# Window attention kernel: v in the second slot with its copies behind the store, k in the third, q in two sections

**Profiler page.** How to read it: one execution, slowest core, us unless ns; L and a number is a source line. 1 busy time by engine, 2 the same in 40 slices (tenths; PEclk the granted TensorE clock), 3 DMA queues, 4 the chain that set the end, 5 groups by cost and what they waited for, 6 DMA issues and landing times. The chain is left out here.

```text
span 5807.1 us, 259520 instructions
## 1 busy us (share of the span) xinstructions
PE 5405.4 (93%) x103687; PEld 4312.7 (74%) x103687; DVE 4213.6 (73%) x8904; ACT 4118.9 (71%) x9010; POOL 3941.2 (68%) x2071
## 2 busy tenths in 40 slices
PE   7999999999999999999999999999999999799887
PEld 5777777777777777777777777777777777688776
DVE  5787887777887888888878888878887778233333
ACT  5777777777777777777777777777777777455554
POOL 5787887877887887888878888878887778100000
PEclk9999999999999999999999999999999999899999
DMA  3444444444444444444444444444444444799998
GB/s 105 145 151 146 151 151 149 150 145 144 151 151 145 153 149 150 151 150 153 149 146 151 149 153 152 151 150 149 151 153 146 144 148 146 285 415 415 398 369 324
DMA packets 533944, 1050.50 MB, mean 181 GB/s; under 512 B 89490, under 2 KB 291202, under 8 KB 533890
## 3 DMA queue, kind: packets, MB, share of 16 engines
q1 hardware_dynamic: 533890, 1049.75, 54.6%
HBM read 522.97 MB, written 314.70 MB: 144 GB/s over the span
## 5 line engine op out<-in xcount | busy, mean ns | idle before, releaser
L302 POOL TENSOR_TENSOR lg<-lg,mx 113x784 f32<-113x784 f32 x1024 | 1563.2, 1527 | 698.2 <-DVE mx L619 695.7
L613 DVE TENSOR_TENSOR lg<-s_bank,bias 113x784 f32<-113x784 f32 x1024 | 991.9, 969 | 737.6 <-PE s_bank L384 677.1
L470 ACT ACTIVATE pT<-p_bank 98x784 f32<-98x784 f32 x1024 | 844.1, 824 | 441.0 <-PE p_bank L368 432.0
L619 DVE TENSOR_REDUCE mx<-lg 113x16 f32<-113x784 f32 x1024 | 993.4, 970 | 56.9
L368 PE MATMUL p_bank<-identity,lg 113*98 113x113 f32 x8192 | 969.7, 261 | 3.6 <-ACT ou L482 2.1
L368 PEld LDWEIGHTS p_bank<-identity,lg 113*98 113x98 f32 x8192 | 842.8, 128 | 6.4 <-POOL lg L302 3.4
L275 POOL TENSOR_TENSOR rs<-tok_var,minus_half 112x14 f32<-112x14 f32 x261 | 676.3, 2591 | 225.7 <-DVE tok_var L571 215.7
L398 PE MATMUL p_bank<-pT,va 98*32 98x49 f32 x32768 | 574.3, 210 | 254.4 <-DMA va<-vv 250.9
L398 PEld LDWEIGHTS p_bank<-pT,va 98*32 98x32 f32 x32768 | 437.7, 110 | 404.6 <-issue 187.7
L290 POOL TENSOR_TENSOR acc<-acc,usq 112x896 f32<-112x896 f32 x256 | 728.4, 2845 | 0.0
L883 ACT ACTIVATE y<-bbank,c_col,a_col 128x256 f32<-128x256 f32 x816 | 460.3, 564 | 351.2 <-PE bbank L845 314.1
(11 more groups left out here) (107 smaller groups left out, 9438.7 us busy)
## 6 DMA issues: line engine op xcount, KB each, us to landing
xr<-x_rec SPq DMA_DIRECT2D x102, 2048.0 KB, 15.8
va<-vv SPq DMA_DIRECT2D x1024, 196.0 KB
x_rec<-rec SPq DMA_DIRECT2D x256, 784.0 KB, 4.4
xs<-in_x SPq DMA_DIRECT2D x256, 392.0 KB, 4.4
rec<-in_x SPq DMA_DIRECT2D x256, 392.0 KB, 4.4
rden<-rden_rows SPq DMA_DIRECT2D x256, 392.0 KB
out<-yo SPq DMA_DIRECT2D x98, 1024.0 KB, 11.3
dsp<-den SPq DMA_DIRECT2D x256, 24.5 KB
```

Of the source, the lines that this page charges most:

```text
L302: nc.gpsimd.tensor_tensor(lv, lv, mx[d % 2][:, :, None].to_broadcast([QR, NH * GP, N]), ALU.subtract).then_inc(shifted, 1)
L470: nc.scalar.activation(pT[d % 2][:, :].rearrange("p (w n) -> p w n", n=N), p_bank[0:N2, :, :].rearrange("p g (w n) -> p (g w) n", n=64)[:, ...
L613: nc.vector.tensor_tensor(lg[d][:, :, :, :], s_bank[0:QR, :, 0:GP * N2].rearrange("p j (g e) -> p j g e", g=GP), bias[:, :, None, :].to_br ...
L619: nc.vector.tensor_reduce(mx[d % 2][:, :], lg[d][:, :, :, :].rearrange("p j g (h m) -> p (j g h) m", m=N), AX_X, ALU.max).then_inc(max_rea ...
```

**Old kernel.**

| what | us |
|---|---|
| median of three runs | 5773.68 |
| lowest and highest | 5762.35, 5780.55 |
| profiled execution, its own time | 5809.23 |
| profiled execution, span | 5807.1 |
| TensorE busy (share of the span) | 5405.4 (93%) |
| VectorE busy | 4213.6 (73%) |
| ScalarE busy | 4118.9 (71%) |
| GpSimd busy | 3941.2 (68%) |

**Task.**

```python
def conv(x):                                  # on the layer-normed x
    xw = windows(x)                           # (windows, 49, 128)
    q, k, v = heads(xw @ w_q) * 16 ** -0.5, heads(xw @ w_k), heads(xw @ w_v)
    attn = softmax(einsum('bhnd,bhmd->bhnm', q, k) + rel_bias)
    o = einsum('bhnm,bhmd->bhnd', attn, v)
    return unwindows(merge(o) @ w_o + b_o)

x = x + conv(_ln_c(x))
t = to_tokens(x)
Wx = batch_norm(_ln_t(t) @ W.T, gamma, beta)
# scan over the tokens: y = sigmoid(Wx_t + y @ V.T)
out = t + scan(Wx)
```

**Patch.** Both parts of v are made in the second slot (d = 1), where k was; k goes to the third slot (d = 2), and q stays in the fourth with its second part in section 1, where the second part of v was. The copies from `vv` to `va` are issued right behind the store of the record, ahead of the loads and of the reciprocals' way out and back. Each group of 49 rows is cut in 48 rows and one; the two single rows of a half share one transfer, so a strip has six copies for four. The wait for the last reader of the old `va` moves from ScalarE to SyncE. ScalarE scales five of the seven tiles of `xn` in the second slot and two in the third (before three and four), and squares `usq` in the fourth slot (before the third).

```diff
-XN_PARTS = [(0, 3), (3, 7)]
+XN_PARTS = {1: (0, 5), 2: (5, 7)}
+VAC = 6
 SHARED = [("xT", 0, 1, 0, 0), ("xT", 1, 1, 0, 0), ("x2T", 0, -3, 0, 1), ("x2T", 1, -3, 0, 1),
-          ("k", 0, 1, 1, 0), ("k", 1, 1, 1, 0), ("u", 0, -3, 1, 1), ("u", 1, -3, 1, 1),
-          ("v", 0, 1, 2, 0), ("o", 0, -2, 2, 1), ("o", 1, -2, 2, 1),
-          ("q", 0, 1, 3, 0), ("q", 1, 1, 3, 0), ("v", 1, 1, 3, 1)]
+          ("v", 0, 1, 1, 0), ("v", 1, 1, 1, 0), ("u", 0, -3, 1, 1), ("u", 1, -3, 1, 1),
+          ("k", 0, 1, 2, 0), ("k", 1, 1, 2, 0), ("o", 0, -2, 2, 1), ("o", 1, -2, 2, 1),
+          ("q", 0, 1, 3, 0), ("q", 1, 1, 3, 1)]
...
                     sp.dma_start(at_strip(x1_rec, s - 3), rec[1 - par][:, :, :]).then_inc(rec_out[1 - par], 16)
+                if exists(s + 1):
+                    sp.wait_ge(evac["v"], 2 * (s + 2))
+                    at_least(sp, av_psum, DS * s)
+                    for h in range(2):
+                        for i in range(2):
+                            sp.dma_start(va[1 - par][h * N:h * N + N - 1, i, :, :, :, :],
+                                         vv[i * N:i * N + N - 1, h, :, :, :, :]).then_inc(va_in[1 - par], 16)
+                        sp.dma_start(va[1 - par][h * N + N - 1:h * N + N, :, :, :, :, :],
+                                     vv[N - 1:N2:N, h, :, :, :, :]).then_inc(va_in[1 - par], 16)
...
                     sp.dma_start(rden[:, :], bass.AP(rows.tensor, rows.offset, [[ST, NH], [0, HS], [1, ST]]))\
                         .then_inc(rden_in, 16)
-                if exists(s + 1):
-                    sp.wait_ge(evac["v"], 2 * (s + 2))
-                    for h in range(2):
-                        for i in range(2):
-                            sp.dma_start(va[1 - par][h * N:h * N + N, i, :, :, :, :],
-                                         vv[i * N:i * N + N, h, :, :, :, :]).then_inc(va_in[1 - par], 16)
...
                 elif what in ("q", "k"):
-                    if what == "k":
-                        pe.wait_ge(evac["xT"], 2 * (strip + 1))
...
                 elif what == "v":
+                    pe.wait_ge(evac["xT"], 2 * (strip + 1))
...
                         if d == 2:
-                            pe.wait_ge(va_in[par], 16 * 4 * nth(half, par))
+                            pe.wait_ge(va_in[par], 16 * VAC * nth(half, par))
...
                         if exists(strip - 1):
-                            act.wait_ge(va_in[par], 16 * 4 * nth(half, par))
-                        at_least(act, av_psum, DS * (strip - 1))
+                            act.wait_ge(va_in[par], 16 * VAC * nth(half, par))
...
-                    if d in (1, 2) and exists(s + 2):
+                    if d in XN_PARTS and exists(s + 2):
...
-                        for t in range(*XN_PARTS[d - 1]):
+                        for t in range(*XN_PARTS[d]):
...
-                    if d == 2 and exists(s - 3):
+                    if d == 3 and exists(s - 3):
                         act.wait_ge(evac["u"], 2 * (s - 2))
                         at_least(act, acc2_done, s - 3)
                         nc.scalar.activation(usq[:, :, :], rec[1 - par][:, :, C:REC], ACT.Square).then_inc(usq_ready, 1)
```

**Effect.** Change in run time: -3.3%.

The changed kernel took 5585.66 us (median of 4 runs, 5576.19 to 5594.56) against 5777.11 us before in the same comparison: a ratio of 0.967, 95% interval 0.9646 to 0.9694. The prediction was 5585 us.

A forecast was written before the change was run, and what follows sets the result against it. The prediction took TensorE to bound the attention phase: 5773.7 us less the 250.9 us wait for the copies gives 5522.8 us at best, and some 60 us of new small waits make 5585 us, range 5525 to 5690 us.

The forecast's parts named there:

- TensorE bounds the attention phase, and its idle time is the wait for the copies of v: Attention phase: TensorE busy 684 of 720 us; nearly all its idle time precedes the weighted sum, 250.9 us over 256 strips.
- The wait ends because the copies go out half a strip earlier: Weighted sum: copies issued behind the store, over half a strip earlier and needed no sooner, end its 0.98 us a strip wait.
- ScalarE's wait for the old copies is mostly off the path: ScalarE's wait of 358.7 us for the old copies to be read should end too, but is mostly off the path.
- The most that the change can give is the wait of 250.9 us: Whole kernel: no TensorE work is added, products only change slots, so at best 5773.7 - 250.9 = 5522.8 us.
- About 60 us come back as small waits, from the second part of q and from less room on GpSimd and VectorE: Attention strips: a quarter of the gain, some 60 us, returns as small new waits in shorter strips, giving 5585 us.
- The place named first: Second part of q, read behind the squares at the fourth slot's end, just ahead of transposes wanting its bank.
- The strongest way to slower: the reciprocals come 1.5 us later with no room on GpSimd, about 5905 us: Reciprocals leave behind six copies and both loads: 0.98 us lost again plus 0.5 us, 256 times; slower by over 0.3%: 0.09.

**Why the forecast of 5585 us held, and where its reasoning did not.**

The main cause of the 191 us is the cut of each copy of 49 rows in 48 rows and one, which the prediction did not weigh at all. With the cut alone, the copies of v left at their old place and the products in their old order, the kernel took 5631.06 us against 5779.55 us, 148 us less. With everything but the cut it took 5755.18 us, 24 us less. Where the copies alone moved data, copies of 49 rows kept the 16 DMA engines at a mean share of 0.45, about what seven busy engines give (0.44); copies of 48 rows reached 0.96. Cutting 49 in 25 and 24 left the share at 0.44 and changed little: 5764.71 us against 5781.97 us. By the rule in the Trainium skill (DMA: Bandwidth & Descriptors, section "Why a DMA increments its semaphore by 16 and not by 1"), 25 and 24 rows go over 5 and 12 engines with, as an estimate, 7 rows on the busiest, the same load as with 49. The trace agrees, with its 0.44.

Point by point, with waits taken between 200 and 4400 us of each trace where they are given per strip or for 4200 us:

- *TensorE bounds the attention phase, and its idle time is the wait for the copies of v.* Right. The idle time there fell from 278.5 to 82.7 us, and TensorE's wait ahead of the weighted sum from 254.4 to 5.1 us.
- *The wait ends because the copies go out half a strip earlier.* This step failed. The earlier place does end that wait without the cut too, but with the new order of products it gains only 24 us: slow copies ahead of the loads and of the reciprocals make those late, and TensorE then waits 0.76 us a strip for the attention output that GpSimd multiplies by the reciprocals. The cut ends nine tenths of the wait at the old place as well (0.95 to 0.09 us a strip). With the cut, the new place and order gave 45 us more (5631.06 to 5585.66 us). At the new place the issues fill time in which SyncE had waited for the store to land before it issued the loads: 4.1 us a strip before (910.4 us over 220 strips), none after.
- *ScalarE's wait for the old copies is mostly off the path.* True only as long as TensorE's own wait hid it: in the kernel before, no wait of TensorE for ScalarE's read of v shows. With TensorE's wait taken out of that kernel alone it took 5693.26 us, 86 us less: ScalarE waited 446.3 us for the old copies in 4200 us, and TensorE 84.3 us for ScalarE's read of v. Both waits hung on the same slow copies; the change ended both.
- *The most that the change can give is the wait of 250.9 us.* This was no bound. With copies of 49 rows at the new place and GpSimd multiplying by constants instead of the reciprocals, the kernel took 5491.41 us against 5781.97 us, 290 us less. TensorE's busy time was not fixed: the same products took 4621.5 us of the attention phase before and 4597.3 us after.
- *About 60 us come back as small waits, from the second part of q and from less room on GpSimd and VectorE.* The size held: TensorE's idle time other than ahead of the weighted sum grew from 24.1 to 77.6 us. The place named first did not. No wait for ScalarE's read of q shows among TensorE's; the largest is 36.4 us before q, for VectorE's read of the output product. That product hangs on the reciprocals, and with constants in their place nothing is left of the wait.
- *The strongest way to slower: the reciprocals come 1.5 us later with no room on GpSimd, about 5905 us.* The first half came true: in one strip of each trace, their return is issued 2.2 us later behind the store (12.56 against 10.39 us), and GpSimd waits 2.4 us a strip for it, where it waited 0.35 us. But GpSimd had the room: its wait for the row maxima, 572.0 us in 4200 us before, is down to 0.8 us. Without the cut the return is later still, GpSimd's wait is 3.5 us, and it spills onto TensorE. Constants instead of the reciprocals gave 5491.41 us even with copies of 49 rows. So some 94 us of the changed kernel still hang on the reciprocals, as far as that run with constant data can tell.

The 45 us between the cut alone and the whole change were not taken apart: how much is the place, the order of the products, or ScalarE's new division of `xn` and `usq` stays open. So the number was right partly by luck. The forecast credited the place with the whole ended wait, and the cut, unmentioned, made that true.

**What to carry to other kernels.**

When a transfer is waited for, look first at how its rows spread over the DMA engines, by the DMA share in a stretch where it runs alone: 0.45 said that on average more than half of the engines stood still, and one row less per copy was worth 148 us where moving the copies and reordering the products was worth 24. A transfer moved forward in a queue makes what stood there late, so the wait may only change its name; look for whoever is next in that queue. And a wait taken out alone shows what stands behind it: here 86 us of the 251 us that the trace put down to it.

**What the runs showed of the hardware.**

A GpSimd operation takes longer when VectorE's addition of the output bias runs beside its start, and the cost moves with the meeting. The groups of GpSimd between 200 and 4400 us (busy us, mean ns, idle before) have the same shapes throughout. Before:

```profile
L302 POOL TENSOR_TENSOR lg<-lg,mx 113x784 f32<-113x784 f32 x880 | 1341.5, 1524 | 574.0 <-DVE mx L619 572.0
L290 POOL TENSOR_TENSOR acc<-acc,usq 112x896 f32<-112x896 f32 x220 | 630.2, 2865 | 0.0
```

After:

```profile
L307 POOL TENSOR_TENSOR lg<-lg,mx 113x784 f32<-113x784 f32 x918 | 1503.3, 1638 | 1.2 <-DVE mx L621 0.8
...
L287 POOL TENSOR_TENSOR oT<-ou,rden 128x784 f32<-128x784 f32 x230 | 478.5, 2080 | 548.3 <-DMA rden<-rden_rows 548.3
L295 POOL TENSOR_TENSOR acc<-acc,usq 112x896 f32<-112x896 f32 x229 | 477.7, 2086 | 0.0
```

The changed kernel with its copies put back behind the return of the reciprocals, where GpSimd mostly stands idle during VectorE's addition:

```profile
L307 POOL TENSOR_TENSOR lg<-lg,mx 113x784 f32<-113x784 f32 x705 | 1058.8, 1502 | 1282.2 <-DVE mx L621 1282.2
...
L295 POOL TENSOR_TENSOR acc<-acc,usq 112x896 f32<-112x896 f32 x177 | 368.1, 2080 | 0.0
L287 POOL TENSOR_TENSOR oT<-ou,rden 128x784 f32<-128x784 f32 x177 | 326.8, 1846 | 231.8 <-DMA rden<-rden_rows 231.8
```

Before, it is mostly the accumulation of `usq` that meets the addition and takes 2865 ns for 2080. After, that accumulation is free of it (2086 ns), and the four subtractions of a strip take 1638 ns for 1502 each and `oT` 2080 for 1846: 0.78 us a strip in sum, as much as the accumulation lost before. VectorE's addition itself takes 1083 ns on average in the kernel with the late copies and 1793 ns after (2000 to 2720 us). One meeting in the timeline after:

```profile
2013.41 1.08 DVE L630 TENSOR_TENSOR rec<-rec,bo 112x896 f32<-112x896 f32 x1
2013.48 2.75 POOL L287 TENSOR_TENSOR oT<-ou,rden 128x784 f32<-128x784 f32 x1 [2.11 <-DMA rden<-rden_rows]
```

The Trainium skill, "SBUF — State Buffer", section "Who interferes with whom", says that a VectorE instruction with two SBUF inputs contends with a GpSimd instruction that reads SBUF. The three traces agree, with some 0.8 us a strip for the pair; no run was made to isolate it.

In that kernel with the late copies, idle time on TensorE was paid for a second time. TensorE stood idle for 2.65 us, waiting for ScalarE's read of v, and in the next 3.3 us its granted clock was 0.50, the lower of its two levels (1.2 and 2.4 GHz); a stretch in that wait and the one behind it:

```profile
2011.50:2013.40 1.90, 0.00 (x0) 0.00 (x0) 1.00 (x2) 0.21 (x1) 1.90 (x2) 1.00 0.19 65
2013.50:2016.80 3.30, 2.97 (x14) 2.97 (x15) 0.69 (x1) 2.66 (x9) 2.65 (x2) 0.50 0.04 8
```

The products right behind that wait took 413 ns on average instead of 279, and the mean granted clock was 0.896 instead of 0.995. Of the 1388 us by which that kernel's span is longer than the changed kernel's (6975.5 against 5587.1 us), 846 us are TensorE's idle time and 542 us are longer busy time for the same products (5930.2 against 5388.1 us).
